# A top-k threshold search on one Trainium2 core: two bits of the threshold a step instead of one

## The chip, the core and the metric

The kernel runs on one core of a Trainium2 chip. A core has five engines that run side by side and wait for each other by semaphores: TensorE (PE, matrix products into PSUM), VectorE (DVE), ScalarE (ACT), GpSimd (POOL) and SyncE (SP, which only issues transfers). The metric is the device time of one execution in microseconds (us).

## The reference, cut to what matters

Tokens go through a delta-rule attention layer, and then through a mixture of experts in which every expert picks its own tokens. What concerns the change is this pick:

```python
scores = xf @ gate_w.T                      # 8192 tokens x 8 experts
scores = (jnp.tanh(scores) + 1.0) * 0.5
vals, idx = jax.lax.top_k(scores.T, k)      # k = 1024 tokens for each expert
...                                         # the experts' two matrix products on xf[idx]
out = xf.at[flat_idx].add(o)                # weighted by vals, added back
```

## The kernel before, in words

Three functions follow each other, each in a block of its own, with a barrier of all engines between two blocks: `attention`, `routing` and `experts`. Within a block each engine has its own list of instructions, written out by hand, and semaphores order the lists.

`routing` finds, for each of the 8 experts, the 1024 tokens (`CAP`) with the highest scores. The scores lie in `val`, 128 partitions by 512 columns (`SL`): 16 partitions (`SEG`) for each expert. ACT takes tanh (L1510), DVE maps it to 0..1 (L1547). Then the expert's threshold is searched by halving, one bit a step, 26 steps (`BITS`). A step is a closed chain between DVE and PE:

- DVE counts, in each partition, the scores that reach the candidate `thr` (L1556). An instruction that also gives a sum shows as two rows in the profile, the operation itself (TENSOR_SCALAR_CACHE_REDUCE) and DVE_READ_ACCUMULATOR.
- PE adds the 16 partitions of each expert by a product with `blkones`, one column into the PSUM tile `r_count` (L1529). Meanwhile DVE works out the next candidate's base (L1557).
- DVE compares the total with 1024 (L1559, `ge`) and adds the result to the base (L1562): this is the next `thr`, which the next count waits for.

Behind the first step's product PE also transposes `val` (L1524), ACT copies the transposed scores out of PSUM (L1512), and POOL splits them into three bf16 parts (L1499, L1502), while DVE goes on with the search. With the threshold found, DVE counts the scores above it and equal to it (L1565, L1566), numbers the picked tokens by two running sums (L1569, L1580), PE transposes the numbers, and DVE and ACT write them as row and tile numbers (L1596, L1516). That ends the block; `experts` begins with one-hot products that turn the numbers into lists of tokens, gathers the tokens, and then runs the experts' products on PE.

Of the kernel before, what the change touches and what calls it, by code (L numbers as in the profile page):

```python
# [26 lines left out]
ACT = mybir.ActivationFunctionType  # L27
AX_X = mybir.AxisListType.X

P = 128  # L30
# [14 lines left out]
N = B * T  # L45
E = 8
CAP = N // E
FF = 1024
FC = FF // P
SEG = P // E  # L50
SL = N // SEG
# [1390 lines left out]


def routing(nc, sem, z_scr, xf_scr, acc_scr, acc_set, ident, blkones, lo_t, hi_t, val_t, one_to_P, tiles_no, tok):
    ctx = ExitStack()
    with ctx:
        def sb(name, shape, dt=F32):
            return ctx.enter_context(nc.sbuf_tensor(name, shape, dt))

        names = ("z_in tanh val cnt tot ge base thr_rdy gt eq ntot need cs1 off1 ties sel cs2 off2 "  # L1450
                 "slot1 tr_ps tr_sb hi lo part const").split()
        s = {n: sem("r_" + n) for n in names}
        val = sb("val", [P, SL])
        msk = sb("msk", [P, SL])
        gtm = sb("gtm", [P, SL])
        rnk = sb("rnk", [P, SL])
        one = sb("one", [P, SL])
        earlier = sb("earlier", [P, P])
        thr = sb("thr", [P, 1])
        base = sb("base", [P, 1])  # L1460
        ge = sb("ge", [P, 1])
        cnt = sb("cnt", [P, 1])
        cnt2 = sb("cnt2", [P, 1])
        need = sb("need", [P, 2])
        off = sb("off", [P, 1])
# [3 lines left out]
        pC, pN, pE, pS = (ctx.enter_context(nc.psum_tensor(f"r_{n}", [P, 512], F32))  # L1469
                          for n in ("count", "above", "equal", "start"))  # L1470
        pT = [ctx.enter_context(nc.psum_tensor(f"r_pT{i}", [P, 512], F32)) for i in range(2)]
        block = ctx.enter_context(nc.Block())
        BITS = 26
        MAGIC = 1.5 * 2.0 ** 23
        in_order = lambda t: t.rearrange("p (x q) -> p q x", q=Q4)
        as_tiles = lambda t: t[:].rearrange("p (q x) -> p q x", q=Q4)
# [3 lines left out]

        @block.sync
        def _(sp):
            sp.dma_start(val[:], z_scr.rearrange("e (s n) -> (e s) n", s=SEG)).then_inc(s["z_in"], 16)
            sp.dma_start(acc_scr.rearrange("(a n) d -> a (n d)", a=P), xf_scr.rearrange("(a n) d -> a (n d)", a=P)
                         ).then_inc(acc_set, 16)

# [20 lines left out]
        @block.scalar  # L1507
        def _(act):
            act.wait_ge(s["z_in"], 16)
            nc.scalar.activation(val[:], val[:], ACT.Tanh).then_inc(s["tanh"], 1)  # L1510
            act.wait_ge(s["tr_ps"], 1)
            nc.scalar.activation(valT[:], pT[1][:], ACT.Copy).then_inc(s["tr_sb"], 1)  # L1512
            act.wait_ge(s["tr_ps"], 2)
            nc.scalar.activation(slotT[:], pT[0][:], ACT.Copy).then_inc(s["tr_sb"], 1)
            act.wait_ge(s["hi"], 3)
            nc.scalar.activation(hi_v, as_tiles(hiT), ACT.Copy).then_inc(s["lo"], 1)  # L1516

        @block.tensor
        def _(pe):
            mm = nc.tensor.matmul  # L1520

            def transposes(i, src):
                for q in range(Q4):
                    last = nc.tensor.transpose(pT[i][:, q * P:(q + 1) * P], src[:, q * P:(q + 1) * P], ident[:])  # L1524
                last.then_inc(s["tr_ps"], 1)

            for i in range(BITS):
                pe.wait_ge(s["cnt"], i + 1)
                mm(pC[:, 0:1], blkones[:], cnt[:], start=True, stop=True).then_inc(s["tot"], 1)  # L1529
                if i == 0:  # L1530
                    transposes(1, val)
            pe.wait_ge(s["gt"], 1)
            mm(pN[:, 0:1], blkones[:], cnt[:], start=True, stop=True).then_inc(s["ntot"], 1)
            pe.wait_ge(s["eq"], 1)
            pe.wait_ge(s["const"], 2)
            mm(pE[:, 0:1], earlier[:], cnt2[:], start=True, stop=True).then_inc(s["off1"], 1)
            pe.wait_ge(s["cs2"], 1)
            mm(pS[:, 0:1], earlier[:], rnk[:, SL - 1:SL], start=True, stop=True).then_inc(s["off2"], 1)
            pe.wait_ge(s["slot1"], 1)
            transposes(0, msk)  # L1540

        @block.vector
        def _(dve):
            ts, tt, stt = nc.vector.tensor_scalar, nc.vector.tensor_tensor, nc.vector.scalar_tensor_tensor
            scan = nc.vector.tensor_tensor_scan
            dve.wait_ge(s["tanh"], 1)
            ts(val[:], val[:], 1.0, 0.5, ALU.add, ALU.mult).then_inc(s["val"], 1)  # L1547
            nc.vector.memset(thr[:], 1.0).then_inc(s["thr_rdy"], 1)
            dve.wait_ge(s["val"], 1)

            for i in range(BITS):
                step = 2.0 ** -i
                dve.wait_ge(s["thr_rdy"], i + 1)
                if i:
                    dve.wait_ge(s["tot"], i)
                ts(msk[:], val[:], thr[:], None, ALU.is_ge, ALU.add, accum_out=cnt[:]).then_inc(s["cnt"], 1)  # L1556
                ts(base[:], thr[:], -step, 0.5 * step if i < BITS - 1 else 0.0, ALU.add, ALU.add).then_inc(s["base"], 1)  # L1557
                dve.wait_ge(s["tot"], i + 1)
                ts(ge[:], pC[:, 0:1], float(CAP), step, ALU.is_ge, ALU.mult).then_inc(s["ge"], 1)  # L1559
                dve.wait_ge(s["ge"], i + 1)  # L1560
                dve.wait_ge(s["base"], i + 1)
                tt(thr[:], base[:], ge[:], ALU.add).then_inc(s["thr_rdy"], 1)  # L1562
            dve.wait_ge(s["thr_rdy"], BITS + 1)

            ts(gtm[:], val[:], thr[:], None, ALU.is_gt, ALU.add, accum_out=cnt[:]).then_inc(s["gt"], 1)  # L1565
            ts(msk[:], val[:], thr[:], None, ALU.is_equal, ALU.add, accum_out=cnt2[:]).then_inc(s["eq"], 1)  # L1566
            dve.wait_ge(s["eq"], 1)
            dve.wait_ge(s["const"], 1)
            scan(rnk[:], one[:], msk[:], 0.0, ALU.mult, ALU.add).then_inc(s["cs1"], 1)  # L1569
            dve.wait_ge(s["ntot"], 1)  # L1570
            ts(need[:, 0:1], pN[:, 0:1], -1.0, float(CAP), ALU.mult, ALU.add).then_inc(s["need"], 1)
            dve.wait_ge(s["need"], 1)
            dve.wait_ge(s["off1"], 1)
            tt(need[:, 1:2], need[:, 0:1], pE[:, 0:1], ALU.subtract).then_inc(s["need"], 1)
            dve.wait_ge(s["need"], 2)
            dve.wait_ge(s["cs1"], 1)
            stt(msk[:], rnk[:], need[:, 1:2], msk[:], ALU.is_le, ALU.mult).then_inc(s["ties"], 1)
            dve.wait_ge(s["ties"], 1)
            dve.wait_ge(s["gt"], 1)
            scan(rnk[:], gtm[:], msk[:], 0.0, ALU.add, ALU.add).then_inc(s["cs2"], 1)  # L1580
            tt(gtm[:], gtm[:], msk[:], ALU.add).then_inc(s["sel"], 1)
            dve.wait_ge(s["off2"], 1)
            nc.vector.tensor_copy(off[:], pS[:, 0:1]).then_inc(s["need"], 1)
            dve.wait_ge(s["need"], 3)
            dve.wait_ge(s["sel"], 1)
            stt(msk[:], rnk[:], off[:], gtm[:], ALU.add, ALU.mult).then_inc(s["slot1"], 1)

            dve.wait_ge(s["tr_ps"], 2)
            dve.wait_ge(s["tr_sb"], 2)
            ts(hiT[:], slotT[:], -0.5 * P - 0.5, 1.0 / P, ALU.add, ALU.mult).then_inc(s["hi"], 1)  # L1590
            dve.wait_ge(s["hi"], 1)
            ts(hiT[:], hiT[:], MAGIC, None, ALU.add).then_inc(s["hi"], 1)
            dve.wait_ge(s["hi"], 2)
            ts(hiT[:], hiT[:], -MAGIC, None, ALU.add).then_inc(s["hi"], 1)
            dve.wait_ge(s["hi"], 3)
            stt(lo_v, as_tiles(hiT), -float(P), as_tiles(slotT), ALU.mult, ALU.add).then_inc(s["lo"], 1)  # L1596
            dve.wait_ge(s["lo"], 2)
# [359 lines left out]
```

## Time and profile before

| | us |
|---|---|
| three runs | 1950.74, 1965.96, 1975.74 (median 1965.96) |
| the profiled execution | 1941.76 |
| its span, first to last instruction | 1940.0 |
| of it the search, first count (L1556) to the count behind the last step (L1565) | 48.80 |

The table of rows further down gives, for a piece of time, the start and the length of an operation in us, the engine, the line, what is written and read, and in square brackets how long the engine stood idle before it and what ended that.

### The profile page before, as it was taken

How to read it: one execution, taken by the hardware profiler on the slowest of the kernel's cores; microseconds unless marked ns; L12 is line 12 of the kernel's file. 1: busy time of each engine (PE TensorE's matmuls, PEld its weight loads, DVE VectorE, ACT ScalarE, POOL GpSimd, SP SyncE). 2: the span in 40 equal slices, each digit the busy share in tenths (PEclk: the TensorE clock that was granted, in tenths of full speed). 3: DMA queues.
4: the chain of work that ended last, by engine and by line, in shares of the span. 5: the costliest groups of instructions: out<-in, count | busy, mean ns of one | idle time of the engine just before them, and what ended most of it. 6: DMA issues, size and time to landing. Idle time of an engine off the chain costs nothing. (4 is left out here: it accounts for less than half of the span.)

```text
span 1940.0 us, 80725 instructions
## 1 busy us (share of the span) xinstructions
PE 1513.6 (78%) x37666; PEld 1040.0 (54%) x37666; DVE 1127.2 (58%) x2679; ACT 627.2 (32%) x941; POOL 458.0 (24%) x400
## 2 busy tenths in 40 slices
PE   4767788787887788888888776743399999999960
PEld 2345565565565565565465455522266666666650
DVE  2573776875874785686685585546624354343226
ACT  1434234234233243334334323120222322223207
POOL 1110212212212212211121121110432333333227
PEclk9887868979878878889888787665599999999985
DMA  2120021121111111112111100142324443323138
GB/s 66 49 48 26 20 54 47 49 50 48 42 43 47 41 36 53 53 28 58 58 29 47 54 20 16 58 155 68 115 39 122 128 119 82 84 78 84 22 83 286
DMA packets 107579, 126.38 MB, mean 65 GB/s; under 512 B 23020, under 2 KB 98540, under 8 KB 107116
## 3 DMA queue, kind: packets, MB, share of 16 engines
q1 hardware_dynamic: 94956, 104.42, 17.8%
q0 software_dynamic: 12288, 16.79, 5.1%
q8 instruction: 296, 4.85, 1.0%
q14 instruction: 39, 0.32, 0.1%
HBM read 86.32 MB, written 43.25 MB: 67 GB/s over the span
## 5 line engine op out<-in xcount | busy, mean ns | idle before, releaser
L1931 PE MATMUL e_pO<-w,hT 128*128 128x256 f32 x1024 | 224.3, 380 | 6.2 <-ACT hT L1745 6.2
L1920 PE MATMUL e_pH<-yT,w 128*128 128x512 f32 x512 | 224.6, 597 | 0.9 <-ACT yT L1730 0.9
L1931 PEld LDWEIGHTS e_pO<-w,hT 128*128 128x128 f32 x1024 | 193.4, 190 | 38.5 <-ACT hT L1745 12.8
L1850 DVE TENSOR_TENSOR O<-e_pO,b 128x256 f32<-128x256 f32 x64 | 27.1, 423 | 274.1 <-PE e_pO L1931 274.1
L386 POOL TENSOR_TENSOR GST<-ST_bd,eGC 128x256 f32<-128x256 f32 x128 | 79.9, 631 | 405.1 <-DVE ST_bd L761 405.1
L1706 POOL DMA_INDIRECT acc_scr<-O,idx x64 | 110.9, 1733 | 214.7 <-DVE O L1852 210.4
L1920 PEld LDWEIGHTS e_pH<-yT,w 128*128 128x128 f32 x512 | 97.3, 191 | 118.0 <-issue 116.4
L1135 PE MATMUL pp<-xnT,w_sb 128*128 128x512 f32 x256 | 148.3, 721 | 8.4 <-DVE K_rows L774 5.8
L746 DVE SCALAR_TENSOR_TENSOR V2T<-chain,parmask,VT_bd 128x128 f32<-128x128 f32 x256 | 75.7, 336 | 132.1 <-PE chain L1059 131.4
L1059 PE MATMUL chain<-M,V_bd 32*32 32x32 f32 x8192 | 113.8, 205 | 34.2 <-issue 34.1
L1745 ACT ACTIVATE hT<-e_pH,b_sb 128x512 f32<-128x512 f32 x128 | 88.0, 687 | 159.6 <-PE e_pH L1920 159.6
L1059 PE MATMUL chain<-MV,S_bd 32*32 32x32 f32 x8192 | 118.6, 210 | 20.4 <-issue 19.8
L1059 PE MATMUL pp<-LPK,K_bd 32*32 32x32 f32 x7168 | 88.5, 202 | 50.2 <-issue 49.6
L1059 PE MATMUL pp<-MV,K_bd 32*32 32x32 f32 x8192 | 97.0, 200 | 36.3 <-issue 35.8
L394 POOL TENSOR_TENSOR K_rows<-K_rows 128x512 f32<-128x512 f32 x32 | 41.8, 1307 | 349.3 <-DVE K_rows L823 349.3
L1059 PEld LDWEIGHTS chain<-M,V_bd 32*32 32x32 f32 x8192 | 95.6, 117 | 39.5 <-issue 35.0
L761 DVE SCALAR_TENSOR_TENSOR ST_bd<-chain,parmask,GST 128x128 f32<-128x128 f32 x256 | 75.5, 335 | 70.9 <-PE chain L1059 65.5
L1059 PEld LDWEIGHTS chain<-MV,S_bd 32*32 32x32 f32 x8192 | 99.8, 121 | 28.3 <-issue 23.4
L403 POOL TENSOR_TENSOR A<-A,X 128x2048 f32<-128x2048 f32 x7 | 50.3, 7187 | 265.8 <-DVE A L727 265.8
L1059 PEld LDWEIGHTS pp<-LPK,K_bd 32*32 32x32 f32 x7168 | 77.2, 113 | 57.0 <-issue 54.7
L1059 PEld LDWEIGHTS pp<-MV,K_bd 32*32 32x32 f32 x8192 | 85.6, 112 | 41.1 <-issue 38.7
L511 ACT ACTIVATE MV<-chain 128x256 f32<-128x256 f32 x128 | 45.6, 382 | 145.1 <-DVE ST_bd L761 145.1
(213 smaller groups left out, 2651.9 us busy)
## 6 DMA issues: line engine op xcount, KB each, us to landing
X<-in_x SPq DMA_DIRECT2D x64, 256.0 KB, 2.9
R<-g_scr SPq DMA_DIRECT2D x16, 512.0 KB
RB<-g_scr SPq DMA_DIRECT2D x16, 512.0 KB
x_scr<-A SPq DMA_DIRECT2D x32, 256.0 KB, 2.5
xf_scr<-XF SPq DMA_DIRECT2D x32, 256.0 KB, 2.9
w<-in_fc1T SPq DMA_DIRECT2D x8, 1024.0 KB, 5.0
w<-in_fc2T SPq DMA_DIRECT2D x8, 1024.0 KB, 7.6
x_sb<-x_scr SPq DMA_DIRECT2D x8, 1024.0 KB, 12.9
```

What stands on the lines that cost most here:

```text
L386: nc.gpsimd.tensor_tensor(GST[:, f].rearrange("p b m i -> p b (m i)"), ST_bd[:, f].rearrange("p b m i -> p b (m i)"), over_cols(fb(eGC[w % ...
L394: nc.gpsimd.tensor_tensor(K_rows[:, :, 0], K_rows[:, :, 0], K_rows[:, :, 1], ALU.add).then_inc(s["k_sum"], 1)
L403: nc.gpsimd.tensor_tensor(A[:], A[:], X[:], ALU.add).then_inc(s["x1_rdy"], 1)
L511: nc.scalar.activation(MV[w % 2][:, f].rearrange("p k (b c t) -> p b c k t", b=B, c=CW)[:, :, c], step_bank(f, c)[:, :, 0:3:2, :], ACT.Cop ...
L746: last = stt(V2T[:, f, :, m, :], step_bank(f, c)[:, :, 1, :], parmask[:, m:m + 1], fb(VT_bd[:, m])[:, f * B:(f + 1) * B, c, :], ALU.mult, ...
L761: last = stt(ST_bd[:, f, :, m, :], ps[:, :, 3, :], parmask[:, m:m + 1], GST[:, f, :, m, :], ALU.mult, ALU.add)
L1059: last = mm(out[r], lhsT[r], rhs[r], start=True, stop=True)
L1135: last = mm(PP[0][:, z, :], w_sb[:, k, kq * D + f * P:kq * D + (f + 1) * P], xnT[:, k, z * 512:(z + 1) * 512], start=k == 0, stop=k == KD - 1)
L1706: pool.indirect_dma_start(acc_scr[:, :], bass.IndirectOffsetOnAxis(ap=idx[e % 2][:, t:t + 1], axis=0), O[:, t, :], None, compute_op=ALU.ad ...
L1745: nc.scalar.activation(hT[:, c, z * 512:(z + 1) * 512], pH[n % NPH][:], ACT.Gelu_apprx_tanh, bias=b1_sb[:, e, c:c + 1]).then_inc(s["h_sb"], 1)
L1920: last = mm(pH[n % NPH][:], w1[i][:, k, c * P:(c + 1) * P], yT[i][:, k, z * 512:(z + 1) * 512], start=k == 0, stop=k == KD - 1)
L1931: last = mm(pO[n % 3][:, 0:D], hT[:, c, t * P:(t + 1) * P], w2[i][:, c, :], start=c == 0, stop=c == FC - 1)
```

## The change

The search settles two bits a step. A first step compares the scores with the quarters 0.25, 0.5 and 0.75 (three counts on DVE) and one more limit just under 0.25 (ACT), so that the start of the quarter in which the threshold lies is known (`start`). The scores are then shifted by it and multiplied by 2**26 (`scaled`). Eleven further steps (`FOURS`) each test three candidates, `cand[:, 1:4]`: DVE counts the scores below the first two, one count after the other, and ACT handles the third by adding the signs of candidate minus score, with the sum into `cnt[:, 3:4]`. So that the sum of signs can be compared with the same constant as the counts, the scores get 64 more columns (`PAD`) that lie below every candidate. The product on PE then has three columns instead of one and waits for DVE's and ACT's counts; the comparison `ge` adds up how many candidates were passed (`passed`), and one instruction works out the next four candidates from it. A last step settles one bit with a single count, as a step did before. In all 13 steps stand where 26 stood. The limits, steps and offsets are filled in by 13 memsets, 12 small products and a copy on DVE, in front of its wait for tanh. What follows the search reads `scaled` instead of `val`, in the same instructions.

The core of the diff:

```diff
-        BITS = 26
+    FOURS = 11
+        UNIT = 2.0 ** 26
+        width = lambda i: 2.0 ** (24 - 2 * i)
...
         @block.scalar
...
+            act.wait_ge(s["val"], 1)
+            act.wait_ge(s["pad"], 1)
+            act.wait_ge(s["tab"], 2)
+            nc.scalar.activation(signs[:], val[:], ACT.Sign, scale=-UNIT, bias=quarters[:, 0:1], accum_out=cnt[:, 3:4]
+                                 ).then_inc(s["acnt"], 1)
             act.wait_ge(s["tr_ps"], 1)
             nc.scalar.activation(valT[:], pT[1][:], ACT.Copy).then_inc(s["tr_sb"], 1)
+            act.wait_ge(s["w"], 1)
+            for i in range(1, FOURS + 1):
+                act.wait_ge(s["thr_rdy"], i)
+                nc.scalar.activation(signs[:], scaled[:], ACT.Sign, scale=-1.0, bias=cand[:, 3:4], accum_out=cnt[:, 3:4]
+                                     ).then_inc(s["acnt"], 1)
...
         @block.tensor
...
-            for i in range(BITS):
+            for i in range(FOURS + 2):
                 pe.wait_ge(s["cnt"], i + 1)
-                mm(pC[:, 0:1], blkones[:], cnt[:], start=True, stop=True).then_inc(s["tot"], 1)
+                first, last = (0, 4) if i == 0 else (1, 4) if i <= FOURS else (1, 2)
+                if i <= FOURS:
+                    pe.wait_ge(s["acnt"], i + 1)
+                mm(pC[:, first:last], blkones[:], cnt[:, first:last], start=True, stop=True).then_inc(s["tot"], 1)
...
         @block.vector
...
-            for i in range(BITS):
-                step = 2.0 ** -i
-                dve.wait_ge(s["thr_rdy"], i + 1)
-                if i:
-                    dve.wait_ge(s["tot"], i)
-                ts(msk[:], val[:], thr[:], None, ALU.is_ge, ALU.add, accum_out=cnt[:]).then_inc(s["cnt"], 1)
-                ts(base[:], thr[:], -step, 0.5 * step if i < BITS - 1 else 0.0, ALU.add, ALU.add).then_inc(s["base"], 1)
-                dve.wait_ge(s["tot"], i + 1)
-                ts(ge[:], pC[:, 0:1], float(CAP), step, ALU.is_ge, ALU.mult).then_inc(s["ge"], 1)
-                dve.wait_ge(s["ge"], i + 1)
-                dve.wait_ge(s["base"], i + 1)
-                tt(thr[:], base[:], ge[:], ALU.add).then_inc(s["thr_rdy"], 1)
+            ts(ge[:], pC[:, 0:4], float(N - CAP), None, ALU.is_le, ALU.add, accum_out=passed[:]).then_inc(s["ge"], 1)
+            dve.wait_ge(s["ge"], 1)
+            ts(start[:], passed[:], 0.25, None, ALU.mult).then_inc(s["base"], 1)
+            dve.wait_ge(s["base"], 1)
+            dve.wait_ge(s["pad"], 1)
+            ts(scaled[:], val[:], start[:], UNIT, ALU.subtract, ALU.mult).then_inc(s["w"], 1)
+            dve.wait_ge(s["w"], 1)
+
+            for i in range(1, FOURS + 1):
+                dve.wait_ge(s["thr_rdy"], i)
+                for k in (1, 2):
+                    last = ts((msk, gtm)[k - 1][:], scaled[:, 0:SL], cand[:, k:k + 1], None, ALU.is_lt, ALU.add, accum_out=cnt[:, k:k + 1])
+                last.then_inc(s["cnt"], 1)
+                ts(base[:], steps[:, i + 1, :], cand[:, 0:1], None, ALU.add).then_inc(s["base"], 1)
                 dve.wait_ge(s["tot"], i + 1)
+                ts(ge[:, 1:4], pC[:, 1:4], float(N - CAP), None, ALU.is_le, ALU.add, accum_out=passed[:]
+                   ).then_inc(s["ge"], 1)
                 dve.wait_ge(s["ge"], i + 1)
                 dve.wait_ge(s["base"], i + 1)
+                stt(cand[:], passed[:].to_broadcast([P, 4]), width(i), base[:], ALU.mult, ALU.add).then_inc(s["thr_rdy"], 1)
```

On DVE, at the start of the search, the order of instructions before was this; the last four rows are one step and come 26 times (names: written tiles, an arrow, read tiles, and the shape of the output):

```order
L1547 TENSOR_SCALAR val<-val 128x512
L1548 MEMSET thr 128x1
L1556 TENSOR_SCALAR msk,cnt<-val,thr 128x512
L1557 TENSOR_SCALAR base<-thr 128x1
L1559 TENSOR_SCALAR ge<-r_count 128x1
L1562 TENSOR_TENSOR thr<-base,ge 128x1
```

In the changed kernel the same place of DVE's list reads so; the last five rows are one step and come 11 times:

```order
L1588 TENSOR_SCALAR val<-val 128x512
L1591 TENSOR_SCALAR msk,cnt<-val,quarters 128x512
L1591 TENSOR_SCALAR gtm,cnt<-val,quarters 128x512
L1591 TENSOR_SCALAR rnk,cnt<-val,quarters 128x512
L1594 TENSOR_SCALAR ge,passed<-r_count 128x4
L1596 TENSOR_SCALAR start<-passed 128x1
L1599 TENSOR_SCALAR scaled<-val,start 128x576
L1605 TENSOR_SCALAR msk,cnt<-scaled,cand 128x512
L1605 TENSOR_SCALAR gtm,cnt<-scaled,cand 128x512
L1607 TENSOR_SCALAR base<-steps,cand 128x4
L1609 TENSOR_SCALAR ge,passed<-r_count 128x3
L1613 SCALAR_TENSOR_TENSOR cand<-passed,base 128x4
```

A step now has two counts in front of the product, and `ge` gives a sum as well, so that it too becomes an operation and a reading of the accumulator.

On ACT the whole block before was this list:

```order
L1510 ACT_TABLE_LOAD
L1510 ACTIVATE val<-val 128x512
L1512 ACTIVATE valT<-r_pT 128x512
L1514 ACTIVATE slotT<-r_pT 128x512
L1516 ACTIVATE slot_tile<-hiT 128x4x128
```

And it is this list in the changed kernel:

```order
L1525 ACT_TABLE_LOAD
L1525 ACTIVATE val<-val 128x512
L1529 ACTIVATE signs,cnt<-val,quarters 128x576
L1532 ACTIVATE valT<-r_pT 128x512
L1536 ACTIVATE signs,cnt<-scaled,cand 128x576 x11
L1539 ACTIVATE slotT<-r_pT 128x512
L1541 ACTIVATE slot_tile<-hiT 128x4x128
```

Twelve sums of signs came in, one ahead of the copy of the transposed scores and eleven behind it; one table load stands at the front, as before.

## Rows read from the trace of the kernel before

**Rows 1.** Chain that ended last, from the routing's end on: start, length, what.

```profile
1360.15 13.24 POOL entry L1683 x5
...
1395.25 15.73 PE e_pH L1920 x32
```

**Rows 2.** Busy time by stretch: PE, PEld, DVE, ACT, POOL; then clock, DMA share, GB/s.

```profile
800.00:1000.00 200.00, 168.52 (x5998) 119.48 (x5997) 148.46 (x320) 65.91 (x98) 42.61 (x39) 0.85 0.17 47
1298.82:1347.62 48.80, 16.19 (x56) 13.66 (x56) 30.87 (x131) 0.60 (x1) 6.55 (x5) 0.50 0.45 151
1395.00:1877.00 482.00, 472.17 (x2096) 314.72 (x2096) 180.66 (x399) 132.54 (x187) 163.00 (x119) 1.00 0.34 78
```

**Rows 3.** Timeline: one undisturbed step of the search (next to last).

```profile
1343.97 0.75 DVE L1556 TENSOR_SCALAR_CACHE_REDUCE msk<-val,thr 128x512 f32<-128x512 f32 x1
...
1344.78 0.59 PE L1529 MATMUL r_count<-cnt,blkones 128*128 128x1 f32 x2 [1.24 <-DVE msk L1556]
1345.41 0.16 DVE L1559 TENSOR_SCALAR ge<-r_count 128x1 f32<-128x1 f32 x1 [0.61 <-PE r_count L1529]
1345.60 0.16 DVE L1562 TENSOR_TENSOR thr<-base,ge 128x1 f32<-128x1 f32 x1
1345.79 0.75 DVE L1556 TENSOR_SCALAR_CACHE_REDUCE msk<-val,thr 128x512 f32<-128x512 f32 x1
```

**Rows 4.** Timeline: two counts in a row, behind the last step.

```profile
1347.62 0.74 DVE L1565 TENSOR_SCALAR_CACHE_REDUCE gtm<-val,thr 128x512 f32<-128x512 f32 x1
...
1348.29 0.74 DVE L1566 TENSOR_SCALAR_CACHE_REDUCE msk<-val,thr 128x512 f32<-128x512 f32 x1
...
1348.95 0.08 DVE L1566 DVE_READ_ACCUMULATOR msk<-val,thr 128x1 f32 x1
1349.07 1.22 DVE L1569 TENSOR_TENSOR_SCAN rnk<-one,msk 128x512 f32<-128x512 f32 x1
```

**Rows 5.** Timeline: from the start of the routing block to the first count.

```profile
1294.90 1.28 ACT L1510 ACT_TABLE_LOAD   x1 [2.03 <-PEq L95]
...
1296.06 0.18 POOL L1496 IOTA tok<- 128x64 bf16 x1
1297.56 0.63 ACT L1510 ACTIVATE val<-val 128x512 f32<-128x512 f32 x1 [1.37 <-DMA val<-z_scr]
1298.22 0.43 DVE L1547 TENSOR_SCALAR val<-val 128x512 f32<-128x512 f32 x1 [12.36 <-ACT val L1510]
1298.60 0.06 DVE L1548 MEMSET thr<- 128x1 f32 x1
1298.82 0.75 DVE L1556 TENSOR_SCALAR_CACHE_REDUCE msk<-val,thr 128x512 f32<-128x512 f32 x1 [0.17 <-DVE thr L1548]
```

**Rows 6.** Timeline: the stretch in which POOL works beside the search.

```profile
1301.87 1.32 POOL L1499 CAST score_parts<-valT 128x512 bf16<-128x512 f32 x1 [5.63 <-ACT valT L1512]
...
1302.27 0.69 DVE L1562 TENSOR_TENSOR thr<-base,ge 128x1 f32<-128x1 f32 x1
...
1306.44 0.91 DVE L1562 TENSOR_TENSOR thr<-base,ge 128x1 f32<-128x1 f32 x1
...
1307.39 1.32 POOL L1499 CAST score_parts<-valT 128x512 bf16<-128x512 f32 x1
```

**Rows 7.** Groups on ACT by shape: busy us, mean ns | idle.

```profile
L1745 ACT ACTIVATE hT<-e_pH,b_sb 128x512 f32<-128x512 f32 x128 | 88.0, 687 | 159.6 <-PE e_pH L1920 159.6
L511 ACT ACTIVATE MV<-chain 128x256 f32<-128x256 f32 x128 | 45.6, 382 | 145.1 <-DVE ST_bd L761 145.1
...
L1512 ACT ACTIVATE valT<-r_pT 128x512 f32<-128x512 f32 x1 | 0.6, 597 | 3.0 <-PE r_pT L1524 3.0
```

**Rows 8.** Timeline: a small product-and-sum on DVE, when the first list is taken.

```profile
1376.02 0.17 DVE L1820 SCALAR_TENSOR_TENSOR lsum<-lst 128x8 f32<-128x8 f32 x1
```

**Rows 9.** Groups on DVE in the search: busy us, mean ns | idle.

```profile
L1557 DVE TENSOR_SCALAR base<-thr 128x1 f32<-128x1 f32 x26 | 3.9, 149 | 0.0
```

**Rows 10.** Timeline: the last work of the routing block.

```profile
1357.49 1.30 DVE L1596 SCALAR_TENSOR_TENSOR slot_row<-hiT,slotT 128x512 bf16<-128x512 f32 x1
```

More of the change, by code:

```diff
@@ L1448, in sb @@
             return ctx.enter_context(nc.sbuf_tensor(name, shape, dt))
-        names = ("z_in tanh val cnt tot ge base thr_rdy gt eq ntot need cs1 off1 ties sel cs2 off2 "
+        names = ("z_in tanh pad val w tab cnt acnt tot ge base thr_rdy gt eq ntot need cs1 off1 ties sel cs2 off2 "
                  "slot1 tr_ps tr_sb hi lo part const").split()
         s = {n: sem("r_" + n) for n in names}
-        val = sb("val", [P, SL])
+        PAD = CAP // SEG
+        val = sb("val", [P, SL + PAD])
+        scaled = sb("scaled", [P, SL + PAD])
+        signs = sb("signs", [P, SL + PAD])
         msk = sb("msk", [P, SL])
@@ L1459, in routing @@
         thr = sb("thr", [P, 1])
-        base = sb("base", [P, 1])
-        ge = sb("ge", [P, 1])
-        cnt = sb("cnt", [P, 1])
+        cand = sb("cand", [P, 4])
+        base = sb("base", [P, 4])
+        quarters = sb("quarters", [P, 4])
+        early = sb("early", [P, 4])
+        steps = sb("steps", [P, FOURS + 2, 4])
+        ge = sb("ge", [P, 4])
+        passed = sb("passed", [P, 1])
+        start = sb("start", [P, 1])
+        cnt = sb("cnt", [P, 4])
         cnt2 = sb("cnt2", [P, 1])
@@ L1482, in _ @@
         def _(sp):
-            sp.dma_start(val[:], z_scr.rearrange("e (s n) -> (e s) n", s=SEG)).then_inc(s["z_in"], 16)
+            sp.dma_start(val[:, 0:SL], z_scr.rearrange("e (s n) -> (e s) n", s=SEG)).then_inc(s["z_in"], 16)
             sp.dma_start(acc_scr.rearrange("(a n) d -> a (n d)", a=P), xf_scr.rearrange("(a n) d -> a (n d)", a=P)
@@ L1509, in _ @@
             act.wait_ge(s["z_in"], 16)
-            nc.scalar.activation(val[:], val[:], ACT.Tanh).then_inc(s["tanh"], 1)
+            nc.scalar.activation(val[:, 0:SL], val[:, 0:SL], ACT.Tanh).then_inc(s["tanh"], 1)
+            act.wait_ge(s["val"], 1)
[3 more added lines that the diff above has]
+                                 ).then_inc(s["acnt"], 1)
             act.wait_ge(s["tr_ps"], 1)
             nc.scalar.activation(valT[:], pT[1][:], ACT.Copy).then_inc(s["tr_sb"], 1)
+            act.wait_ge(s["w"], 1)
[3 more added lines that the diff above has]
+                                     ).then_inc(s["acnt"], 1)
             act.wait_ge(s["tr_ps"], 2)
@@ L1532, in _ @@
             pe.wait_ge(s["gt"], 1)
-            mm(pN[:, 0:1], blkones[:], cnt[:], start=True, stop=True).then_inc(s["ntot"], 1)
+            mm(pN[:, 0:1], blkones[:], cnt[:, 0:1], start=True, stop=True).then_inc(s["ntot"], 1)
             pe.wait_ge(s["eq"], 1)
@@ L1545, in _ @@
             scan = nc.vector.tensor_tensor_scan
+            nc.vector.memset(val[:, SL:SL + PAD], -1.0).then_inc(s["pad"], 1)
+            for k in range(4):
+                last = nc.vector.memset(steps[:, 0, k:k + 1], float(k))
+                nc.vector.memset(early[:, k:k + 1], -1.0 if k == 3 else 0.0)
+                last = nc.vector.memset(quarters[:, k:k + 1], 0.25 * UNIT - 1.0 if k == 0 else 0.25 * (k + 1))
+            last.then_inc(s["tab"], 1)
+            dve.wait_ge(s["tab"], 1)
@@ L1546, in _ @@
+            for i in range(1, FOURS + 2):
+                last = stt(steps[:, i, :], steps[:, 0, :], max(width(i), 2.0), early[:], ALU.mult, ALU.add)
+            last.then_inc(s["tab"], 1)
+            dve.wait_ge(s["tab"], 2)
+            nc.vector.tensor_copy(cand[:], steps[:, 1, :]).then_inc(s["thr_rdy"], 1)
             dve.wait_ge(s["tanh"], 1)
-            ts(val[:], val[:], 1.0, 0.5, ALU.add, ALU.mult).then_inc(s["val"], 1)
-            nc.vector.memset(thr[:], 1.0).then_inc(s["thr_rdy"], 1)
+            ts(val[:, 0:SL], val[:, 0:SL], 1.0, 0.5, ALU.add, ALU.mult).then_inc(s["val"], 1)
@@ L1549, in _ @@
             dve.wait_ge(s["val"], 1)
-            for i in range(BITS):
-                step = 2.0 ** -i
-                dve.wait_ge(s["thr_rdy"], i + 1)
-                if i:
-                    dve.wait_ge(s["tot"], i)
-                ts(msk[:], val[:], thr[:], None, ALU.is_ge, ALU.add, accum_out=cnt[:]).then_inc(s["cnt"], 1)
-                ts(base[:], thr[:], -step, 0.5 * step if i < BITS - 1 else 0.0, ALU.add, ALU.add).then_inc(s["base"], 1)
+            for k in (1, 2, 3):
+                last = ts((msk, gtm, rnk)[k - 1][:], val[:, 0:SL], quarters[:, k:k + 1], None, ALU.is_lt, ALU.add, accum_out=cnt[:, k - 1:k])
@@ new lines, in _ @@
+            last.then_inc(s["cnt"], 1)
+            dve.wait_ge(s["tot"], 1)
+            ts(ge[:], pC[:, 0:4], float(N - CAP), None, ALU.is_le, ALU.add, accum_out=passed[:]).then_inc(s["ge"], 1)
[5 more added lines that the diff above has]
+            dve.wait_ge(s["w"], 1)
@@ L1558, in _ @@
+            for i in range(1, FOURS + 1):
+                dve.wait_ge(s["thr_rdy"], i)
+                for k in (1, 2):
+                    last = ts((msk, gtm)[k - 1][:], scaled[:, 0:SL], cand[:, k:k + 1], None, ALU.is_lt, ALU.add, accum_out=cnt[:, k:k + 1])
+                last.then_inc(s["cnt"], 1)
+                ts(base[:], steps[:, i + 1, :], cand[:, 0:1], None, ALU.add).then_inc(s["base"], 1)
                 dve.wait_ge(s["tot"], i + 1)
-                ts(ge[:], pC[:, 0:1], float(CAP), step, ALU.is_ge, ALU.mult).then_inc(s["ge"], 1)
+                ts(ge[:, 1:4], pC[:, 1:4], float(N - CAP), None, ALU.is_le, ALU.add, accum_out=passed[:]
+                   ).then_inc(s["ge"], 1)
@@ L1560, in _ @@
                 dve.wait_ge(s["ge"], i + 1)
                 dve.wait_ge(s["base"], i + 1)
-                tt(thr[:], base[:], ge[:], ALU.add).then_inc(s["thr_rdy"], 1)
-            dve.wait_ge(s["thr_rdy"], BITS + 1)
-            ts(gtm[:], val[:], thr[:], None, ALU.is_gt, ALU.add, accum_out=cnt[:]).then_inc(s["gt"], 1)
-            ts(msk[:], val[:], thr[:], None, ALU.is_equal, ALU.add, accum_out=cnt2[:]).then_inc(s["eq"], 1)
+                stt(cand[:], passed[:].to_broadcast([P, 4]), width(i), base[:], ALU.mult, ALU.add).then_inc(s["thr_rdy"], 1)
@@ new lines, in _ @@
+            dve.wait_ge(s["thr_rdy"], FOURS + 1)
+            ts(msk[:], scaled[:, 0:SL], cand[:, 1:2], None, ALU.is_lt, ALU.add, accum_out=cnt[:, 1:2]).then_inc(s["cnt"], 1)
+            dve.wait_ge(s["tot"], FOURS + 2)
+            ts(ge[:, 0:1], pC[:, 1:2], float(N - CAP), 2.0, ALU.is_le, ALU.mult).then_inc(s["ge"], 1)
+            dve.wait_ge(s["ge"], FOURS + 2)
+            tt(thr[:], cand[:, 0:1], ge[:, 0:1], ALU.add).then_inc(s["thr_rdy"], 1)
+            dve.wait_ge(s["thr_rdy"], FOURS + 2)
@@ L1567, in _ @@
+            ts(gtm[:], scaled[:, 0:SL], thr[:], None, ALU.is_gt, ALU.add, accum_out=cnt[:, 0:1]).then_inc(s["gt"], 1)
+            ts(msk[:], scaled[:, 0:SL], thr[:], None, ALU.is_equal, ALU.add, accum_out=cnt2[:]).then_inc(s["eq"], 1)
             dve.wait_ge(s["eq"], 1)
```

## The prediction

> **What bounds the kernel now.** I read the chain of work that ended last first. It runs back through the experts' products to the start of `experts` [rows 1]; the barrier in front hides what came before, so the end of `routing` has to be looked up in the timeline. Its last work is DVE's, which ends at 1357.49 + 1.30 = 1358.79 [rows 10], just ahead of the chain's first pieces. So what the routing block gains on DVE, the rest gets whole, as long as the experts' part keeps its length. The table by stretch shows how little overlaps in the search: in its 48.80 us DVE is busy for 30.87 us, PE for 16.19, ACT for 0.60 and POOL for 6.55 [rows 2]. No engine is full. DVE and PE take turns, and the price is the length of one turn, times 26.
>
> The timeline of one step gives that turn: from count to count 1345.79 - 1343.97 = 1.82 us [rows 3]. It splits into count to product 0.81 (1344.78 - 1343.97), product to `ge` 0.63, `ge` to `thr` 0.19, `thr` to the next count 0.19. 26 x 1.82 = 47.32. Of the other 1.48, two `thr` additions of 0.69 and 0.91 instead of 0.16, at a time when POOL works [rows 6], make 0.53 + 0.75 = 1.28; 0.20 I leave as it is.
>
> **The change part by part.** Removed are 26 turns of 1.82; put in are one first step, 11 steps of two bits, and one last step of the old kind.
>
> *A step of two bits.* The second count on DVE follows the first directly. Two counts in a row start 1348.29 - 1347.62 = 0.67 apart [rows 4], so the product starts 0.67 + 0.81 = 1.48 after the first count. The product has three columns instead of one; beside the 0.59 that it takes with one [rows 3], I price two more at nothing, so 0.63 stays. `ge` now gives a sum, so a reading of the accumulator comes behind it; such a reading takes 0.08 [rows 4], so I take 0.19 + 0.08 = 0.27. Its bounds: nothing, and 0.40, as a count with a sum takes 0.75 [rows 3] where an operation on the same 512 columns without one takes 0.43 [rows 5], a difference of 0.32, with the reading 0.40. I take the low value because most of the 0.32 will go with the columns, and here there are three. The four candidates come from one product-and-sum; on eight columns that takes 0.17 [rows 8] instead of 0.16, so 0.20 to the next count. `base` still lies beside the product: 0.15 [rows 9] against the 0.61 that DVE idles there [rows 3]. Sum: 1.48 + 0.63 + 0.27 + 0.20 = 2.58, times 11 = 28.4.
>
> *ACT beside it.* tanh over 512 columns takes 0.63 [rows 5]. 256 columns more cost 597 - 382 = 215 ns, 0.84 ns each, so 64 more are 0.05; a form with a bias from a tile takes 687 where a plain one takes 597, so 0.09 [rows 7]. That is 0.77. No ACT operation before gives a sum; I price its reading like DVE's, 0.08. With 0.03 to start and 0.05 to the product, ACT is done 0.93 after `cand`, DVE 1.48: hidden, with 0.55 to spare. In step 1 the copy of the transposed scores (0.60 [rows 7]) stands in front of the signs, as the transposes now follow a later first product; that uses up the 0.55 once, and then costs some 0.05.
>
> By these rows a count costs ACT no more than DVE. The Trainium skill (ScalarE: Activation LUTs, Rules for kernel authors) advises to put simple arithmetic on VectorE rather than on ScalarE; by that the third count would belong on DVE, a step would be 0.67 longer, and the change would win 11 x 0.67 = 7.4 us less than in my sum.
>
> *PE's wait.* The product now waits for two semaphores. Price: between nothing and 0.13. The upper end is the first count, which waits for two and starts 0.16 after the memset's end at 1298.66 [rows 5], where a count otherwise starts 0.03 after `thr` (1345.76 to 1345.79 [rows 3]). I take nothing, since ACT's signal comes early.
>
> *First step.* Two more counts 1.34, then 0.81 + 0.63 + 0.27; then `start`, 0.15 + 0.04, and `scaled`, for 576 columns 0.43 x 576 / 512 = 0.48, + 0.04. Sum 3.76. *Last step:* 1.82.
>
> *Tables in front.* DVE idles 12.36 us before tanh is done [rows 5]. From 1294.90, 13 memsets of 0.06 (0.8), 12 products of 0.17 (2.0), a copy and two waits (0.3) end at 1298.0, before 1298.22: hidden, even one after the other. Uncovered case: if POOL's first work holds them up until 1296.24 [rows 5], they end at 1298.5, and 0.3 is lost.
>
> *POOL beside the search.* Its five operations (1301.87 to 1308.71 [rows 6]) move back with the transposes and fall on steps 1 to 3. I keep the 1.48 of before; bounds: nothing, and three waits of 0.75, that is 0.8 more.
>
> Sum: 3.76 + 28.38 + 1.82 + 1.48 = 35.4 us for 48.8: **13.4 us less**. Against the profiled execution 1941.76 - 13.4 = 1928.4. That one is 24.2 below the median of the runs; since what is timed are such runs, I forecast 1965.96 - 13.4 = **1952.6**. Bounds of the gain: with the dear `ge` (0.32 x 11 = 3.5), the dear wait (1.4), POOL 0.8 and the tables 0.3 it is 7.4; with a free sum (0.9) and no disturbance by POOL (1.5) it is 15.8.
>
> **The rivals.**
>
> *ACT ends last.* The sum on ACT isn't shown anywhere. If reading it cost as much as the dearest fixed row on ACT, the table load of 1.28 [rows 5], or if each step loaded a table, ACT would be done at 0.03 + 0.77 + 1.28 + 0.05 = 2.13, which is 0.65 behind DVE: 7.2 us in 11 steps, gain 6.2, time 1959.8. From 1.48 on it costs, from 1.48 + 13.4 / 11 = 2.70 on nothing is won. Against it: ACT's list has one table load, at the front.
>
> *POOL holds DVE longer.* `base` has four columns now. With one column it was not held up, its 26 average 0.149 [rows 9], although POOL worked beside three of them; but `thr` was. If `base` too has to wait out an operation of 1.32 on POOL, the 0.61 behind the product no longer covers it, and 0.7 is lost in three steps, 2.1; with the 0.8 from above the gain is 10.5, time 1955.5. The Trainium skill (SBUF — State Buffer, Who interferes with whom) gives such a rule: an operation with one input and no sum can use VectorE's second port, which GpSimd shares, and then one waits for the whole of the other.
>
> *Slower: the clock.* The experts' 482 us run at a granted clock of 1.00 after a stretch at 0.50, the attention at 0.85 [rows 2]. If that higher level hung on the length of the quiet stretch, and a shorter one left the experts at 0.85, they would take 482 x (1 / 0.85 - 1) = 85 us more: 1965.96 - 13.4 + 85 = 2037.6. It decides from a mean clock of 482 / (482 + 13.4) = 0.973 downwards. Against it: the clock rises only after products run without gaps again, and most of the quiet stretch stays.
>
> **How the numbers follow.** Chances: forecast 0.75, ACT last 0.12, POOL 0.10, clock 0.03. The forecast's own range is 1950.2 to 1958.6, and both middle rivals end within 2 us of it. The spread of the runs is wider, 1950.74 to 1975.74. Lowest run less the largest gain is 1934.9, highest run less the smallest 1968.3; because the profiled execution lay lower still, I go down to 1930. Two per cent, 39 us, about what a measurement of this kernel can tell from no change, is nearly the whole search: within 2% 0.94, faster 0.03 (from the spread), slower 0.03 (the clock).
>
> **What would show it.** In the trace after: pairs of counts 0.67 apart; a step of 2.58 us; ACT's signs ending before the second count; PE's products released by DVE and not by ACT; `ge` with its reading near 0.25; 34 to 37 us from the first count to the two behind the search; the experts' stretch still 482 us at 1.00. The prediction is wrong if a step is over 3 us, if PE is released by ACT, or if the part behind the search changes its length.

## The result, and the profile after

The changed kernel takes 1944.51 us (median of 20 runs, 1932.34 to 1956.77) where the kernel before takes 1963.71 (median of 20, 1944.4 to 1975.74). The ratio is 0.9919, with a 95% interval of 0.9897 to 0.9942: 15.9 us less, between 11.4 and 20.2. That is faster by less than 2%. The ratio goes by the means and leaves out the two longest runs of the kernel before, which belong to a slower state, so it is smaller than the 19.2 us between the medians.

A correction first: the description of the change above has the limits of the first step wrong. DVE counts against 0.5, 0.75 and 1.0, and ACT's limit lies just under 0.25. The number of counts, and so the prediction's sum, is the same. Both searches end at a step of 2 units of 2**-26: the old one spent its first step on the limit 1.0, which is one of the four limits of the new first step.

The profiled execution takes 1942.2 us, against 1941.76 before, as if nothing had been won. The reason is in front of the change: the routing block starts at 1308.66 in this trace and at 1294.90 in the one before [rows 5], after the same code of the attention. Over the ten traces of this study the start lies anywhere from 1294.90 to 1325.94. The earliest is the only trace of the kernel before, so the traces alone leave open that the change delays the attention; but 14 us more in the attention would have eaten up the gain of the 20 runs. So I compare the pieces behind that start: the routing block takes 50.15 and 50.24 us in two traces of the changed kernel. This is the table by stretch of the changed kernel; its columns are those of [rows 2]. The first row is the search, from the first count to the first count behind it.

```profile
1312.50:1346.70 34.20, 8.58 (x30) 7.14 (x30) 25.91 (x102) 10.90 (x25) 6.55 (x5) 0.50 0.65 215
...
1395.00:1878.00 483.00, 472.56 (x2096) 314.80 (x2096) 180.71 (x400) 132.09 (x186) 163.03 (x119) 1.00 0.34 78
```

The search went from 48.80 us to 34.20. ACT is busy for 10.90 us in it where it had 0.60, DVE for 25.91 instead of 30.87, and PE for 8.58 instead of 16.19. The experts' stretch runs at a granted clock of 1.00, as before. One undisturbed step in the timeline of the changed kernel answers to [rows 3]:

```profile
1324.88 0.78 ACT L1536 ACTIVATE signs<-scaled,cand 128x576 f32<-128x576 f32 x1 [1.63 <-DVE cand L1613]
1324.88 0.75 DVE L1605 TENSOR_SCALAR_CACHE_REDUCE msk<-scaled,cand 128x512 f32<-128x512 f32 x1
...
1325.56 0.74 DVE L1605 TENSOR_SCALAR_CACHE_REDUCE gtm<-scaled,cand 128x512 f32<-128x512 f32 x1
1325.57 0.19 ACT L1536 ACTIVATION_READ_ACCUMULATOR signs<-scaled,cand 128x1 f32 x1
...
1326.22 0.23 DVE L1607 TENSOR_SCALAR base<-steps,cand 128x4 f32<-128x4 f32 x1
...
1326.36 0.59 PE L1557 MATMUL r_count<-cnt,blkones 128*128 128x3 f32 x2 [1.91 <-DVE gtm L1605]
1326.98 0.16 DVE L1609 TENSOR_SCALAR_CACHE_REDUCE ge<-r_count 128x3 f32<-128x3 f32 x1 [0.54 <-PE r_count L1557]
1327.07 0.08 DVE L1609 DVE_READ_ACCUMULATOR ge<-r_count 128x1 f32 x1
1327.19 0.16 DVE L1613 SCALAR_TENSOR_TENSOR cand<-passed,base 128x4 f32<-128x4 f32 x1
1327.38 0.74 DVE L1605 TENSOR_SCALAR_CACHE_REDUCE msk<-scaled,cand 128x512 f32<-128x512 f32 x1
```

The step takes 1327.38 - 1324.88 = 2.50 us. ACT starts with DVE's first count and has read its sum at 1325.76, before the second count is over; the product is released by DVE's second count (`gtm L1605`), 1.48 after the start. The sum in `ge` costs little: its reading starts 0.09 after the start of `ge`, and `cand` starts 0.21 after it, where 0.19 stood between `ge` and `thr`.

The first steps lie beside POOL's work, as those of [rows 6] did:

```profile
1315.47 0.15 DVE L1596 TENSOR_SCALAR start<-passed 128x1 f32<-128x1 f32 x1
1315.93 0.52 DVE L1599 TENSOR_SCALAR scaled<-val,start 128x576 f32<-128x576 f32 x1 [0.31 <-DVE start L1596]
...
1316.88 1.33 POOL L1514 CAST score_parts<-valT 128x512 bf16<-128x512 f32 x1 [6.88 <-ACT valT L1532]
...
1317.82 0.41 DVE L1607 TENSOR_SCALAR base<-steps,cand 128x4 f32<-128x4 f32 x1
...
1318.29 1.28 POOL L1517 TENSOR_TENSOR valT<-valT,score_parts 128x512 f32<-128x512 f32 x1
...
1318.79 0.80 DVE L1613 SCALAR_TENSOR_TENSOR cand<-passed,base 128x4 f32<-128x4 f32 x1
...
1321.93 0.42 DVE L1613 SCALAR_TENSOR_TENSOR cand<-passed,base 128x4 f32<-128x4 f32 x1
```

`cand` takes 0.80 and 0.42 instead of 0.16, which is 0.90 together; by the third one POOL is done. `base` takes 0.41 once, but the product covers that. Both holds end where an operation of POOL ends: `base` at 1318.23 beside 1318.21, the first `cand` at 1319.59 beside 1319.57. The rescaling starts 0.46 after `start`, where I had put 0.19; more on that below.

### The profile page after: what moved, and what is told of

The parts are those of the page before. It is cut to its first block and busy times, and to the rows that moved or that the text cites. A ratio compares the mean times of both kernels' runs of the same rounds, so it can differ in the third digit from the quotient of the medians.

```text
span 1940.5 us, 80669 instructions
## 1 busy us (share of the span) xinstructions
PE 1520.7 (78%) x37640; PEld 1043.2 (54%) x37640; DVE 1124.5 (58%) x2676; ACT 638.3 (33%) x965; POOL 458.2 (24%) x400
```

## The experiments

All times in this table are read inside the trace of each run: the search from first count to first count behind it, the rest of the block from there to the first operation of the next block (`eps_c` on POOL), and the whole routing block. What a block has beyond the two, 3.65 to 3.92 us, lies ahead of the first count, where ACT waits for the scores to be loaded. Each row is one execution. The six variants above the last were timed once each, at 1946.08 to 1962.50 us, which says nothing at this spread.

| kernel | search | rest | block |
|---|---|---|---|
| before | 48.80 | 11.72 | 64.44 |
| the change | 34.20 | 12.11 | 50.15 |
| the change, again | 34.24 | 12.11 | 50.24 |
| third count on DVE | 41.85 | 11.73 | 57.42 |
| signs twice | 36.62 | 12.12 | 52.59 |
| POOL after the search | 33.30 | 14.93 | 52.11 |
| padding's wait early | 34.21 | 12.10 | 50.22 |
| four memsets more | 34.20 | 11.73 | 49.63 |
| one bit a step, scaled | 48.37 | 11.72 | 63.75 |
| five parts a step | 32.09 | 11.73 | 47.56 |

**My theory** is that a step's length is DVE's counts plus one turn to PE and back, with ACT's count free beside them. **The rivals** are that ACT or PE's second wait ends last, that POOL holds DVE, and that not the two bits but the rescaled scores make it faster.

### Is two bits for one turn what wins?

The first step and the rescaling stay; behind them each of 23 steps has one count on DVE and settles one bit; the comparison keeps its sum, and ACT's sums and the last step go.

```diff
-    FOURS = 11
+    TWOS = 23
-        width = lambda i: 2.0 ** (24 - 2 * i)
+        width = lambda i: 2.0 ** (24 - i)
...
-                for k in (1, 2):
+                for k in (1,):
...
-                ts(ge[:, 1:4], pC[:, 1:4], float(N - CAP), None, ALU.is_le, ALU.add, accum_out=passed[:]
+                ts(ge[:, 1:2], pC[:, 1:2], float(N - CAP), None, ALU.is_le, ALU.add, accum_out=passed[:]
...
```

> The first step and the rescaling stay, but behind them one bit is settled a step, in 23 steps with one count on VectorE and none on ScalarE. If the gain comes from settling two bits for 2.50 us instead of two times 1.82, this search takes 3.98 - 0.14 for the first step, 23 x 1.83 and 1 to 1.5 for GpSimd: about 47, nearly the 48.8 of the kernel before. If the rescaling or the changed comparison were what made it faster, it would end near 34. Also read: the time from the last count to the start of the next block, 0.39 us longer in the changed kernel than before; without ScalarE's loop it should be 11.05 as before, if ScalarE's longer list is what it depends on.

The search takes 48.37 us, hardly less than before. I had expected 47. The undisturbed steps take 1.83 as expected, but in this form POOL held the first ones for longer: two candidates took 1.25 and 1.08 instead of 0.16. The rescaling by itself wins next to nothing, so the gain is the two bits. The expectation on the rest of the block (11.72, as before) came out, but its reason did not: see the last experiments.

### Is ACT's count hidden?

The third candidate goes to DVE, as a third count:

```diff
-            for i in range(1, FOURS + 1):
-                act.wait_ge(s["thr_rdy"], i)
-                nc.scalar.activation(signs[:], scaled[:], ACT.Sign, scale=-1.0, bias=cand[:, 3:4], accum_out=cnt[:, 3:4]
-                                     ).then_inc(s["acnt"], 1)
...
-                for k in (1, 2):
-                    last = ts((msk, gtm)[k - 1][:], scaled[:, 0:SL], cand[:, k:k + 1], None, ALU.is_lt, ALU.add, accum_out=cnt[:, k:k + 1])
+                for k in (1, 2, 3):
+                    last = ts((msk, gtm, rnk)[k - 1][:], scaled[:, 0:SL], cand[:, k:k + 1], None, ALU.is_lt, ALU.add, accum_out=cnt[:, k:k + 1])
```

> The third candidate of each of the eleven steps is counted on VectorE, behind the other two; ScalarE's sums of signs leave the loop. Read is the length of a step and of the search (34.2 us in the changed kernel, 2.50 a step), inside the trace. If ScalarE's work was hidden, as I think, a step grows by a third count, 0.67, to 3.17 us, and the search by 7.4 to 41.6. If ScalarE's signal, or the wait for two engines on TensorE, had ended last, the step would grow by less than 0.67, and if it had cost more than a count, the step would get shorter.

The timeline of a late step:

```profile
1338.87 0.75 DVE L1600 TENSOR_SCALAR_CACHE_REDUCE msk<-scaled,cand 128x512 f32<-128x512 f32 x1
...
1339.54 0.74 DVE L1600 TENSOR_SCALAR_CACHE_REDUCE gtm<-scaled,cand 128x512 f32<-128x512 f32 x1
...
1340.21 0.74 DVE L1600 TENSOR_SCALAR_CACHE_REDUCE rnk<-scaled,cand 128x512 f32<-128x512 f32 x1
...
1342.04 0.75 DVE L1600 TENSOR_SCALAR_CACHE_REDUCE msk<-scaled,cand 128x512 f32<-128x512 f32 x1
```

A step takes 1342.04 - 1338.87 = 3.17, just the 0.67 more of one count, and the search 41.85, which is 7.65 more (11 x 0.67 = 7.4, the rest beside POOL). So ACT's signal and PE's wait for it cost nothing in the change. In this run's first step of three counts POOL held `base` for 1.10, longer than the product takes, and `ge` started 0.88 behind the product instead of 0.63: that is the rival about POOL at work.

To see how much room there is, ACT makes a second, unused sum in each step:

```diff
+                nc.scalar.activation(signs2[:], scaled[:], ACT.Sign, scale=-1.0, bias=cand[:, 2:3], accum_out=spare[:])
                 nc.scalar.activation(signs[:], scaled[:], ACT.Sign, scale=-1.0, bias=cand[:, 3:4], accum_out=cnt[:, 3:4]
...
```

> ScalarE makes a second, unused sum of signs ahead of its own in each step. In the changed kernel its sum is read 0.88 us after the candidates are there, and the product starts at 1.48. If the spare time is real and ScalarE overlaps the reading of one sum with the next, it is done at 0.69 + 0.88 = 1.57, the product starts near 1.62, and a step takes 2.64 instead of 2.50, the search 1.5 us more, with TensorE released by ScalarE. If the two do not overlap, it is done at 1.76, a step takes 2.83, the search 3.6 us more. If ScalarE had already ended last, a step would grow by its whole 0.69 to 0.88, the search by 7.6 to 9.7.

Again a step from the timeline:

```profile
1342.45 0.78 ACT L1538 ACTIVATE signs<-scaled,cand 128x576 f32<-128x576 f32 x1 [1.15 <-DVE cand L1616]
...
1343.22 0.76 ACT L1539 ACTIVATE signs<-scaled,cand 128x576 f32<-128x576 f32 x1
...
1343.89 0.19 ACT L1539 ACTIVATION_READ_ACCUMULATOR signs<-scaled,cand 128x1 f32 x1
...
1344.22 0.56 PE L1560 MATMUL r_count<-cnt,blkones 128*128 128x3 f32 x2 [2.21 <-ACT signs L1539]
```

Now the product is released by ACT, at 1344.22 - 1342.45 = 1.77, and a step takes 2.77. That lies between my two cases: one sum follows the other after 0.77, so the reading overlaps by half, and PE starts 0.14 after the end of the last reading, not 0.05. For the change this puts ACT's arrival at 0.88 + 0.14 = 1.02 against 1.48. ACT has 0.46 to spare.

### What does POOL cost?

```diff
             pool.wait_ge(s["tr_sb"], 1)
+            pool.wait_ge(s["thr_rdy"], FOURS + 2)
```

> GpSimd splits the scores only when the search is over. In the changed kernel the first three steps take 3.14, 2.76 and 2.50 us, with the candidates' operation at 0.80 and 0.42 instead of 0.16. If GpSimd's work is what holds it, all steps take 2.50, and the search gets 0.9 us shorter; base, which took 0.41 once, takes 0.23 everywhere. If the first steps are long for another reason, nothing changes there. GpSimd's 6.6 us then lie beside the running sums behind the search, which read two tiles too, so I expect that part to grow by 1 to 3 us, and the routing as a whole not to gain.

The rows of the two operations (least, median and most ns of one):

```profile
L1608 DVE TENSOR_SCALAR base<-steps,cand x11: 225/225/227, 1325.0 to 1350.0; 128x4 f32<-128x4 f32 x11
L1614 DVE SCALAR_TENSOR_TENSOR cand<-passed,base x11: 162/163/163, 1326.0 to 1351.0; 128x4 f32<-128x4 f32 x11
```

All eleven are alike now, and the search is 0.90 shorter, at 33.30: that is POOL's whole price in the search. It comes back behind it. The rest of the block grows from 12.11 to 14.93, since the running sums there meet POOL instead (the second takes 1.97 where it took 1.22), and the block is 1.96 longer than the change's. Beside the search is the better place for POOL's work.

### What delays the rescaling?

```diff
             dve.wait_ge(s["base"], 1)
-            dve.wait_ge(s["pad"], 1)
             ts(scaled[:], val[:], start[:], UNIT, ALU.subtract, ALU.mult).then_inc(s["w"], 1)
```

The wait now stands ahead of the one for tanh.

> The wait for the padding's memset moves from just ahead of the rescaling to ahead of the wait for tanh, so that the rescaling waits for one semaphore only. In the changed kernel the rescaling starts 0.46 us after the start of the operation before it, 0.27 more than such a pair takes elsewhere. If the second wait costs that, the gap falls to 0.19 and the search to 33.9. If it comes from something else, such as the fetch of instructions at this place, it stays at 0.46.

```profile
1319.35 0.15 DVE L1597 TENSOR_SCALAR start<-passed 128x1 f32<-128x1 f32 x1
1319.54 0.52 DVE L1599 TENSOR_SCALAR scaled<-val,start 128x576 f32<-128x576 f32 x1
...
1321.43 0.68 DVE L1607 TENSOR_SCALAR base<-steps,cand 128x4 f32<-128x4 f32 x1
...
1322.40 1.07 DVE L1613 SCALAR_TENSOR_TENSOR cand<-passed,base 128x4 f32<-128x4 f32 x1
```

The gap falls to 0.19, and yet the search stays at 34.21: `cand` is ready sooner and waits longer, 1.07 instead of 0.80, as POOL's operations come no earlier; the first starts 4.38 after the first count in both traces. The second wait looked like the cause of the gap. But the kernels with one bit a step and with five parts keep both waits and have 0.19 too. So I added four memsets at the front of DVE's list and left the waits alone:

```diff
+            for q in range(4):
+                nc.vector.memset(rnk[:, q:q + 1], 0.0)
             nc.vector.memset(val[:, SL:SL + PAD], -1.0).then_inc(s["pad"], 1)
```

> The changed kernel with four memsets of one column added at the front of VectorE's list, 4 x 0.03 to 0.06 us, which its 1.58 us of waiting for tanh hides; both waits stay in front of the rescaling. Open is the gap there: 0.46 from start to start in the changed kernel and in three variants, 0.19 with the padding's wait moved, but 0.19 too in the variants with one bit a step and with five parts, which keep both waits and have other numbers of instructions ahead. If the second wait makes the gap, it stays at 0.46. If it is the place in the list of instructions, it changes with the four instructions, to 0.19 or to another place.

```profile
1330.15 0.15 DVE L1598 TENSOR_SCALAR start<-passed 128x1 f32<-128x1 f32 x1
1330.34 0.52 DVE L1601 TENSOR_SCALAR scaled<-val,start 128x576 f32<-128x576 f32 x1
```

The gap is 0.19 with both waits in place, so the second wait isn't its cause; it changed with four instructions put ahead of it in DVE's list. The same four instructions also took 0.38 from the rest of the block, 11.73 instead of 12.11, with ACT's list unchanged. That difference is not in any operation of the block. In the change, and then with four memsets more:

```profile
1356.58 1.34 ACT L1541 ACTIVATE slot_tile<-hiT 128x512 bf16<-128x512 f32 x1 [1.49 <-DVE hiT L1651]
1358.81 0.10 POOL L1737 MEMSET eps_c<- 128x1 f32 x1 [35.09 <-POOLq L1451]
```

```profile
1371.26 1.34 ACT L1541 ACTIVATE slot_tile<-hiT 128x512 bf16<-128x512 f32 x1 [1.49 <-DVE hiT L1653]
1373.11 0.10 POOL L1739 MEMSET eps_c<- 128x1 f32 x1 [34.70 <-POOLq L1451]
```

In both traces the block's last operation starts 9.88 after the first count behind the search. From its end to the next block it is 0.89 in the first and 0.51 in the second, as in the kernel before: only the hand-over between the blocks got longer. ACT's longer list, on which I had put that part, isn't the cause either; the version with five parts has nine more sums on ACT than the change, and 11.73. The other runs fit DVE's list as well: with signs twice and with POOL after the search, where DVE's list is unchanged, the gap is 0.46 and the hand-over 0.89, and with the third count on DVE, which alters the list behind the gap, the gap is 0.46 and the hand-over 0.51. What exactly happens at these places in the list was not tried further and stays open.

### A version with five parts a step

As ACT has room for nearly one more sum, each step can test four candidates, two on each engine. Ten such steps cover the range, and the last step of one bit goes:

```diff
-    FOURS = 11
+    FIVES = 10
-        width = lambda i: 2.0 ** (24 - 2 * i)
+        width = lambda i: 2.0 * 5.0 ** (FIVES - i)
...
+                for k in (3, 4):
+                    nc.scalar.activation((signs, signs2)[k - 3][:], scaled[:], ACT.Sign, scale=-1.0, bias=cand[:, k:k + 1],
+                                         accum_out=cnt[:, k:k + 1]).then_inc(s["acnt"], 1)
```

> Five parts a step instead of four: VectorE counts two candidates, ScalarE sums signs for two more, ten steps with widths 2 x 5^(10-i), and no last step of one bit. By the run with two sums of signs a step takes 2.77 us, so ten take 27.7; with the first step 3.98 and GpSimd's 0.9 the search takes 32.5 us instead of 34.2, so the routing gets 1.7 us shorter than in the changed kernel, and some 15 to 16 shorter than before. In the whole time that is 0.8 to 0.9% against the kernel before, and not to be told from the changed kernel. If the four columns of the product or the fifth column of the candidates cost something, the steps are over 2.8 and the search is no shorter than 34.2.

> The changed kernel as it is, for a comparison on the same chip with the version of five parts and the kernel before. If the whole gain is the search, it stays at 0.7% of the time (14 us), within a few us that single executions differ by. The start of the routing block, 1294.9 in one trace and 1308.7 in the other, comes out different again though nothing ahead of it is changed, while the block itself takes 50.2 us again. If the change had made the attention longer, the block would start some 14 us later than in the kernel before in every run.

The waits show that ACT is now what PE waits for, 2.2 us in each of the ten steps (total, times and longest):

```profile
PE r_count L1558 <- ACT signs L1538: 22.3, 10, 2.4
```

An undisturbed step takes 2.77 us, as expected. The search, expected at 32.5, came out shorter because the gap ahead of the rescaling is 0.19 here and POOL's work costs less. Search and block are 32.09 and 47.56 us, 2.1 and 2.7 shorter than the change's in the same session; of the 2.7, 0.38 is the rest of the block, which changes with the place in the list. Whole times on this chip: five parts 1943.24 (12 runs), ratio to the kernel before 0.9917, 0.9887 to 0.9947; the change 1946.87 (12 runs), ratio 0.9956, 0.9926 to 0.9986. The kernel before took 1957.35 (23 runs). The intervals overlap, so by whole times the two versions can't be told apart; inside the trace five parts is ahead. For the change itself this ratio means 8.6 us (2.7 to 14.5), less than the 15.9 of the first set, and the 0.7% that I expected lies just inside the interval.

The block starts at 1317.40 in the change's second trace and takes 50.24 us. From that start to the end of the execution it is 1950.72 - 1317.40 = 633.32 us, in the first trace 1942.2 - 1308.66 = 633.54, and before 1941.76 - 1294.90 = 646.86. The differences, 13.54 and 13.32 us, are the change seen without the attention.

## Why the prediction was right, and where not

- **The total.** Forecast were 13.4 us less and 1952.6, by the cost terms between 1950.2 and 1958.6, and with the spread of the runs between 1930 and 1968.3. Measured is 1944.51: below the range of the terms, inside the wide one. The gain of 15.9 (11.4 to 20.2) lies just above the upper end of the forecast 7.4 to 15.8. The median is 8 below my figure; medians of the kernel before differ by as much between sets of runs (1965.96 for three runs, 1963.71 for the 20 that contain them, 1957.35 for another 23). From the start of the routing on the gain is 13.3 to 13.5 in the traces, and that this meets 13.4 is chance: the search won 14.6, which is 1.2 more than forecast, and about as much was lost behind it, as the points below show.
- **The step of two bits.** 2.58 forecast, 2.50 measured. The second count at 0.67 and the product at 1.48 came out. The term that was mis-sized is the sum in `ge`: I added the whole reading of 0.08, and it costs 0.02, as it overlaps with `ge`. The dear bound of 0.40 is far off: with three columns and a sum `ge` takes 0.16, as it did with one column and none.
- **ACT beside it.** The operation takes 0.775 where I worked out 0.77. Its reading takes 0.19, not DVE's 0.08, but starts before the operation is shown as ended; with the hand-over ACT is done at 1.02, not 0.93. The reason held, with 0.46 to spare instead of 0.55. In the first step of two bits ACT started 0.23 late, behind the copy, and PE was still released by DVE, so the 0.05 that I had put there did not fall due. The rival that ACT ends last is rejected: the product is released by DVE's second count. The Trainium skill (ScalarE: Activation LUTs, Rules for kernel authors) advises to put simple arithmetic on VectorE; in the run with the third count on DVE that costs 7.65 us, where I had worked out 7.4, so here the measurement decides for ACT.
- **PE's second wait** costs nothing, as taken: the step with three counts on DVE, without a wait for ACT, is longer by just its count.
- **The first step.** 3.76 forecast, 1316.48 - 1312.50 = 3.98 measured. The missed term is the gap of 0.46 ahead of the rescaling, 0.27 more than I put; it came and went with DVE's list.
- **POOL.** 1.48 taken over, 0.90 measured. The rival's mechanism is real, though: with four columns `base` is held up, 0.41 here and up to 1.34 in the variants, where with one column its mean of 26 stayed at 0.149 [rows 9]. In the change the product covers it, so the rival's price did not fall due; with a third count on DVE it did once. The Trainium skill's rule (SBUF — State Buffer, Who interferes with whom) that an operation with one input and no sum can wait for GpSimd agrees with these rows.
- **The tables in front** are done at 1310.45, and DVE then waits 1.58 for tanh: hidden, as forecast.
- **Behind the search** I expected no change, and named one as a sign of being wrong. This step failed: the rest of the block grew by 0.39, all of it in the hand-over to the next block, and the run with four memsets shows that this hangs on DVE's list. From the next block to the end it is 583.4 and 583.1 us in the two traces of the change and 582.4 before. Over all ten traces, with the same code there, it lies between 582.4 and 584.0. Most of that is how soon the clock rises: in the first 6 us of the experts' products (`e_pH`) the mean granted clock is 0.71 before, in the shortest of the ten, 0.61 and 0.65 in the change, and 0.50 and 0.52 in the two longest; a microsecond later it is 1.00 in all. For the change, 0.10 and 0.06 of 6 us are 0.6 and 0.4 of the 1.0 and 0.7 us, by estimate. Two traces of one kernel differ in this too, so it isn't shown to come from the change.
- **The clock.** The experts ran at 1.00 as before, but for these first microseconds; the slower rival fell.

By terms: search 35.4 forecast, 34.20 measured (first step +0.22, eleven steps -0.88, POOL -0.58), and a third of the 1.2 us won there beyond the forecast was lost again in the hand-over behind the block.

## What to carry to other kernels

Where two engines take turns with small work, count the turn, not the work: a second count added 0.67 to a turn of 1.82, and a turn that settles two bits for 2.50 beats two of 1.82. An idle third engine took work for nothing here, as it arrived before the last of the others; doubling its work in a trial shows how much room there is, and here that led to a step in five parts. When whole executions differ by 30 us and the change is worth 14, read the changed block inside the trace, from its own start.

## What I had not expected of the hardware

- A sum on ACT shows as an operation and a reading of 0.19; two sums in a row start 0.77 apart, and PE's product starts 0.14 after the last reading.
- The four-column `base` takes 0.225 where the one-column `base` took 0.149, and POOL held it up, which it did not do to the one-column form. The two also differ in an operand (a column of a tile now, constants before), so which of the two makes the difference isn't shown.
- Four small instructions added at the front of DVE's list shortened the hand-over behind the routing block from 0.89 to 0.51 us and a gap inside it from 0.46 to 0.19, with nothing else changed; the second won nothing, as `cand` then waited longer for POOL.
- The same attention code ended anywhere between 1294.9 and 1325.9 us in ten traces, at mean granted clocks of the whole execution from 0.844 down to 0.827.
